# Stage three of a fused graph network: the addition of the own rows moves from TensorE and ScalarE to VectorE

**Profiler page.** The page is one execution under the profiler, slowest core; times in us unless marked ns, Lnnn a source line. Parts: engine busy times, 40 slices in busy tenths (PEclk is TensorE's granted clock), DMA queues, the critical chain, the costliest instruction groups (busy, mean ns, idle before and its releaser), DMA issues. The chain is left out here.

```text
span 2341.9 us, 47937 instructions
## 1 busy us (share of the span) xinstructions
PE 1763.3 (75%) x11800; PEld 1562.1 (67%) x11800; DVE 2014.3 (86%) x8211; ACT 1328.9 (57%) x3517; POOL 1682.0 (72%) x1956
## 2 busy tenths in 40 slices
PE   0000998999896999999998888888886666666666
PEld 0000897878785888888886777777775555555565
DVE  6988776666665999999997999999996899999999
ACT  4888454444442111111111677767776898999897
POOL 5566777777775777777774777777775777777774
PEclk9999999999998999999999999999998799999999
DMA  6786898888886898898886889989997587887786
GB/s 219 266 292 233 258 293 256 254 254 255 254 257 176 234 253 250 253 250 248 250 251 201 240 249 253 256 252 257 257 251 212 151 208 204 207 214 205 205 211 172
DMA packets 618308, 553.89 MB, mean 237 GB/s; under 512 B 75633, under 2 KB 578647, under 8 KB 618000
## 3 DMA queue, kind: packets, MB, share of 16 engines
q1 hardware_dynamic: 374064, 311.88, 44.0%
q0 software_dynamic: 52672, 109.59, 21.6%
q10 hardware_dynamic: 191296, 129.32, 17.0%
HBM read 343.54 MB, written 207.75 MB: 235 GB/s over the span
## 5 line engine op out<-in xcount | busy, mean ns | idle before, releaser
L692 POOL DMA_INDIRECT rows<-tab,idx x1202 | 1166.4, 970 | 412.5 <-issue 345.8
L798 ACT ACTIVATE sage<-bank,b_col 128x256 f32<-128x256 f32 x392 | 186.1, 475 | 620.0 <-PE bank L960 606.7
L692 POOL DMA_INDIRECT rows<-tab_c,idx x405 | 388.2, 958 | 140.8 <-issue 107.7
L934 PE MATMUL bank<-mask,rows 128*128 128x128 f32 (+1 forms) x2352 | 421.0, 316 | 58.7 <-DMA rows<-tab,idx 56.7
L934 PEld LDWEIGHTS bank<-mask,rows 128*128 128x128 f32 x2352 | 371.8, 192 | 113.6 <-issue 63.5
L1376 DVE TENSOR_SCALAR mask<-iota,dcol 128x256 f32<-128x256 f32 (+1 forms) x1215 | 409.7, 366 | 0.3
L1396 DVE TENSOR_TENSOR sage<-bank,sage 128x256 f32<-128x256 f32 x392 | 163.7, 418 | 176.9 <-PE bank L934 173.0
L1008 PEld LDWEIGHTS bank<-rows,mask 128*128 128x128 f32 x1568 | 203.5, 198 | 140.9 <-issue 102.2
L1008 PE MATMUL bank<-rows,mask 128*128 128x128 f32 x1568 | 224.9, 288 | 89.5 <-DMA rows<-tab,idx 82.6
L1041 PE MATMUL bank<-ident,mask 128*128 128x128 f32 x784 | 136.2, 299 | 164.6 <-ACT mask L862 162.1
L959 PE MATMUL bank<-sage,wcat 128*128 128x256 f32 x784 | 235.4, 382 | 0.0
(11 more groups left out here) (228 smaller groups left out, 3588.5 us busy)
## 6 DMA issues: line engine op xcount, KB each, us to landing
sage<-inv_d SPq DMA_DIRECT2D x392, 128.0 KB
turned<-sage ACTq DMA_DIRECT2D x392, 128.0 KB
tab<-sage ACTq DMA_DIRECT2D x392, 128.0 KB
sage<-turned SPq DMA_DIRECT2D x392, 128.0 KB
tab_c<-sage ACTq DMA_DIRECT2D x196, 132.0 KB
own_w<-tab_c SPq DMA_DIRECT2D x196, 132.0 KB, 2.8
tab<-sage SPq DMA_DIRECT2D x49, 512.0 KB, 3.5
xin<-tab SPq DMA_DIRECT2D x196, 128.0 KB
```

The source lines that it names most:

```text
L692: eng.indirect_dma_start(out=rows[:, s.win[w], 0:width], out_offset=None, in_=table, in_offset=bass.IndirectOffsetOnAxis(ap=idx[:, s.w + w ...
L798: eng.activation(new_t[:, o.v, :], ps_zz[ph][o.t % len(ps_zz[ph])][:, 0:TILE], ACT.Identity, bias=b_col[:, ph - 1:ph]).then_inc(S["z_a"], 1)
L934: m = eng.matmul(to[:, a:b], rows[:, s.win[w], 0:D], mask[:, s.mw[w], c:c + b - a], start=(w == 1), stop=(w == 2))
```

**Old kernel.**

| | before |
|---|---|
| median of 3 runs | 2339.77 us (2338.01 to 2343.2) |
| the profiled execution | 2343.72 us, span 2341.9 us |
| VectorE busy | 2014.3 us (86%) |
| TensorE busy | 1763.3 us (75%) |
| GpSimd busy | 1682.0 us (72%) |
| ScalarE busy | 1328.9 us (57%) |

**Task.**

```python
def sage_conv(h, Wl, b, Wr):
    agg = segment_sum(h[src], dst, N) * inv_deg
    return agg @ Wl.T + b + h @ Wr.T
edge_index = stack([src, dst])
h = maximum(_layernorm(x), 0.0)
x = x + _L0_gnn_ref(h, ...)      # three sage_conv, each with leaky_relu 0.01
h = maximum(_layernorm(x), 0.0)
x = x + _L1_gnn_ref(h, ...)      # attention over the same edges
```

**Patch.** In stage three the product of the identity with the own term and ScalarE's copy are gone. The mask products now start each half of the bank themselves. VectorE reads the finished bank and the own term and writes their sum to `act`, one tile behind the mask products; the semaphore `sum_v` stands where `z_a` and, for the reuse of `own_t`, `agg_done` stood.

```diff
@@ SyncE, loads of the own term
-                        wait(eng, S["dense_done" if ph < LAYERS else "agg_done"], kept(ph, g.t, OWN))
+                        wait(eng, S["dense_done" if ph < LAYERS else "sum_v"], kept(ph, g.t, OWN))
@@ ScalarE, phase_3
-                o = s.at(-1)
-                if o.there:
-
-                    eng.wait_ge(S["agg_done"], ka + o.t + 1)
-                    wait(eng, S["x1_v"], o.t - 1)
-                    eng.activation(act[:, o.b, :, :].rearrange("p j d -> p (j d)"), ps_y[o.t % len(ps_y)][:, 0:TILE],
-                                   ACT.Copy).then_inc(S["z_a"], 1)
@@ TensorE, phase_3
-                    own_there(eng, s, LAYERS)
-                    wait(eng, S["z_a"], kept(LAYERS, s.t, len(ps_y)))
+                    wait(eng, S["sum_v"], kept(LAYERS, s.t, len(ps_y)))
                     to = ps_y[s.t % len(ps_y)]
-                    eng.matmul(to[:, 0:TILE], ident[:, :], own_t[:, s.v, :], start=True, stop=False)
                     eng.wait_ge(S["mask_done"], ka + s.t + 1)
                     rows_there(eng, s, LAYERS)
                     for j in range(2):
                         for n in range(2):
                             m = eng.matmul(to[:, j * D:(j + 1) * D], mask[:, s.mw[j + n], (1 - n) * P:(2 - n) * P],
-                                           rows[:, s.win[j + n], 0:D], start=False, stop=(j == 1 and n == 1))
+                                           rows[:, s.win[j + n], 0:D], start=(n == 0), stop=(n == 1))
@@ TensorE, ahead of the attention stage
-            eng.wait_ge(S["z_a"], LAYERS * NG)
+            eng.wait_ge(S["sum_v"], LAYERS * NG)
@@ VectorE, phase_3
+                o = s.at(-1)
+                if o.there:
+                    eng.wait_ge(S["agg_done"], ka + o.t + 1)
+                    own_there(eng, o, LAYERS)
+                    wait(eng, S["x1_v"], o.t - 1)
+                    eng.tensor_tensor(act[:, o.b, :, :].rearrange("p j d -> p (j d)"), ps_y[o.t % len(ps_y)][:, 0:TILE],
+                                      own_t[:, o.v, :], ALU.add).then_inc(S["sum_v"], 1)
                 mask_part(s.at(3), LAYERS, 0)
                 if f.there:
 
-                    eng.wait_ge(S["z_a"], ka + f.t + 1)
+                    eng.wait_ge(S["sum_v"], ka + f.t + 1)
```

**Predicted.** The prediction took VectorE to become stage three's bound at 2.94 us a tile against the gathers' 2.63 us: 59 us, plus 3 to 6 us idle less a little for shorter masks, summed as 2340 + 61 = 2401 us, range 2388 to 2414 us.

**Outcome.** The kernel now needs 1.2% more time.

The changed kernel takes 2369.43 us (median of 6 runs, 2368.49 to 2370.86) against 2340.71 us (median of 6, 2338.01 to 2344.81): 28.7 us slower, ratio 1.0122, 95% interval [1.0109, 1.0135]. The prediction had the direction and about twice the size: 61 us, with a range that began at 2388 us.

A forecast was written before the change was run, and what follows sets the result against it.

The forecast's parts named there:

- GpSimd's gathers set the pace before: Stage three: a gather issues every 1.28 us, 0.972 us plus a gap of about 0.3 us, giving 2.63 us a tile.
- Savings on TensorE and ScalarE buy nothing: Stage three: two 0.386 us products and a 0.378 us copy go per tile, but neither engine sets the pace.
- VectorE becomes the bound at 2.94 us a tile: Stage three: 2.52 + 0.42 us exceeds the gathers' 2.63 us; 0.30 us a tile, 196 times, costs 59 us.
- The price of the addition: Stage three, VectorE: an addition out of PSUM, shaped like that of earlier stages, adds 0.418 us a tile.
- VectorE's load before: Stage three: VectorE is busy 2.52 us of 2.63 us a tile, 95.7%, with only 0.11 us to spare.
- shorter masks: Stage three, VectorE: masks run shorter beside rarer gathers, taking a few tenths off the 3 to 6 us idle allowance.
- Shrinking by a tenth: Stage three rival: with less neighbouring traffic VectorE's instructions shrink 0.3 us a tile, time stays 2339 us; within 0.2%: 3%.
- A few microseconds for a VectorE that is not quite full: Stage three: VectorE stays 0.5 to 1% idle, adding 3 to 6 us.
- the 59 us of the sum ahead of its allowance: Stage three: 0.30 us a tile, 196 times, before the 3 to 6 us for VectorE's idle time.

**Why the prediction was right in direction and twice too large.**

**Main cause.** The change puts 0.324 us a tile on VectorE, measured with the gathers of stage three taken out of both kernels: 2.385 us a tile before, 2.709 us after, with VectorE busy 399.65 and 400.00 of 400 us. With gathers, the pace before was 2.645 us. So 0.26 us of the added work fell into time that VectorE had over, half of it idle (0.131 us) and half of it instructions, the masks above all, that took longer beside gathers (0.129 us), and the rest, plus 0.053 us that gathers still hold it up, showed: 2.762 us, 0.117 us more a tile, 23 of the 28.7 us. That the addition alone does it was shown with the product and the copy kept and the addition put on VectorE besides: 2370.9 us, as slow as the changed kernel (2369.43 us).

**GpSimd's gathers set the pace before: right.** They came every 1.28 us and were never held back by full buffers, and without them the kernel before took 2290.09 us, 52 us less. The ordinary tile (the median) took 2.52 us with them and 2.37 us without.

**Savings on TensorE and ScalarE buy nothing: right.** They were worth less than these runs can show: 2370.9 us (2365.1 to 2373.92) with the product and the copy put back and the addition kept, against 2369.43 us.

**VectorE becomes the bound at 2.94 us a tile: right in the main on the engine, wrong on the size.** Its need is 2.709 us, which sets the ordinary tile (2.70 us). But GpSimd is as full: with gathers stretched to 1029 ns, its busy time and gaps fill all of the 400 us looked at. Two terms of the sum were mis-sized.

- *The price of the addition, taken as 0.418 us from its record in earlier stages.* Its record here is 389 ns, and each record overlaps the next by 78 ns. What it adds is 0.31 us: a second addition raised the pace by 0.310 us and the kernel to 2429.18 us. With 0.017 us by which the instruction behind it became slower, the term is 0.324 us, 0.094 us less than summed, or 18 us over 196 tiles.
- *VectorE's load before, taken as 2.52 us from its busy time.* Its need was 2.385 us. The difference, 0.13 us a tile or 26 us, was mostly (0.11 us) stall inside the records of the masks: 393 ns in the mean with gathers, 340 ns without. A mask that started 0.5 to 0.6 us into a gather took 468 ns. When VectorE had slack, it stalled behind gathers; once it was full, its masks fell to 346 ns and the gathers rose from 972 to 1029 ns. For shorter masks the prediction allowed only a few tenths of 3 to 6 us, so at most about 2 us in the whole kernel.

**Shrinking by a tenth, named as the way to no change: half right.** Busy time did contain waiting, but of the gathers' making, not of the products' and copies': with both kept and the addition put on VectorE besides, the masks are as short (344 ns). And it was 0.13 us a tile, not the 0.3 us that would have kept the time.

**A few microseconds for a VectorE that is not quite full: too small.** It lost 0.053 us a tile to gathers, 10 us, instead of 3 to 6 us. The ordinary tile runs at 2.70 us with or without gathers; the surplus comes in few tiles, 0.029 us of it as single waits of VectorE for products, some of which wait for rows. GpSimd is 1 to 3 tiles ahead, where the buffers allow 11, so it has little lead to cover such a wait. Moving the addition to another place in VectorE's list changed neither the time (2370.92 us) nor the gathers (1034 ns).

The terms close: from the 59 us of the sum ahead of its allowance, 18 and 26 us come off and 10 us go on. Another 2 to 3 us come off since the pace before was 2.645 us over the stage, not the 2.63 us of the stretch that was read. That leaves 22 to 23 us, against 23 us by the pace in stage three. The remaining 4 to 6 us of the measured difference lie outside that pace. By the profiles most of them, 3.6 us, lie in the attention stage, whose instructions are the same. Whether they are scatter is open: that stage took 527.1 and 529.3 us in two other kernels that keep ScalarE's copy, and 528.2 to 531.2 us in three without it.

**What stays open.** Why GpSimd doesn't build up a lead although its gathers, unstretched, would need less than VectorE: two of 944 ns with gaps of 0.3 us come to 2.5 us. It does so where VectorE needs 3.07 us a tile, up to 11 tiles. At 2.70 us its gathers come out longer by just about what it could gain, which fits two engines that hold each other up in turn. That was argued from the meeting times of masks, x1 and gathers; no run isolated what stretches a gather.

**What to carry to other kernels.**

Price an added VectorE instruction by the distance from start to start of its like on a full engine, not by its record: here 0.31 to 0.33 us, by what stood ahead of it, for a record of 0.38 to 0.44 us. Where a second engine sets the pace, don't take the busy time of the nearly full one as its need: look for instructions of one shape that come in two lengths, and ask what runs beside the long ones. An engine's spare time hides added work only up to its slack: of the 0.324 us of the first addition nearly two thirds were hidden (0.117 us a tile showed), and of the second nothing (0.310 us).

**What the runs showed of the hardware that was not expected.**

- VectorE's masks (256 columns, SBUF to SBUF) took longer beside GpSimd's indirect gathers when they started in the middle of one: 468 ns at 0.5 to 0.6 us after its start, 334 ns at 0.2 to 0.3 us, 342 ns at 1.0 to 1.1 us.
- A gather's own record grew from 944 to 1132 ns in the changed kernel where the instructions that make x1 ran in its middle. Two SBUF operands are not enough for it (944 ns beside the addition of the attention bias, which reads two as well), and which instruction at which moment does it was not isolated.
- Once VectorE was full, its masks fell from 393 to 346 ns while the gathers rose from 972 to 1029 ns, so the stall moved to the other engine. Slack alone doesn't decide it: with the addition made twice, where GpSimd had time over and VectorE none, 25 of 268 masks started 0.5 to 0.6 us into a gather and lasted 529 ns.
- VectorE's records overlap the next by 76 to 105 ns, by profile, at unchanged distances from start to start. The same leaky ReLU takes 333 instead of 316 ns from start to start behind an addition; the addition itself takes 308 ns behind a small statistics instruction, and 331 to 334 ns behind another addition or a mask.
